# A convolution block on eight cores: x in two transfers, and the first bias as a vector

## The chip, the cores and the metric

The kernel is one program that runs on all 8 cores of one Trainium2 chip at the same time. Each core has TensorE (matrix products), VectorE and ScalarE (elementwise work and functions), GpSimd, and SyncE, which here only issues transfers (DMA) between the chip's memory (HBM) and the core's SBUF. Products go to PSUM, 8 banks of 128 partitions. The engines run on their own and wait for each other by semaphores. Four images are split over eight cores, half an image each, without traffic between cores. The metric is the time of one execution in microseconds of the slowest core.

## The reference

x has the shape (4, 32, 48, 48), in 32-bit floats. Two blocks follow each other; all of the change lies in the first two lines of the first one.

```python
# block 0: b, c, h, w = 4, 32, 48, 48
x = gelu(ln2d(conv1x1(inp, p1_w, p1_b), n1_g, n1_b))      # <- the change is here
# ln2d: (x - mean over channels) / sqrt(var over channels + 1e-6) * g + b
x_cnn, attn_in = split(x, 2)                              # 16 channels each
x_cnn = gelu(dwconv3x3(x_cnn, dw_w, dw_b)); ch_ia = sigmoid(mlp(mean of x_cnn))
attn = channel attention of attn_in (1x1 and 3x3 depthwise qkv, 8 heads, v scaled by ch_ia)
x_cnn = sigmoid(mlp(attn)) * conv1x1(x_cnn, pc_w, pc_b)
y = gelu(conv1x1(concat(x_cnn, attn), cat_w, cat_b)) + inp
f = conv1x1(ln2d(y, n2_g, n2_b), f1_w, f1_b)
x = conv1x1(f[:, :32] * f[:, 32:], f2_w, f2_b) + y
# block 1: layer norm, projection, depthwise conv and a gated state term in four
# orientations of the image, averaged; then layer norm and a two-layer MLP, each with a shortcut
```

Both layer norms run over the 32 channels of one pixel.

## The kernel before, in words

Each core holds its image with partition = (column phase, channel), 4 phases of 32 channels, and 48 rows of 12 columns, 576 values per partition. The work on it is done in two halves of 288 columns, called c = 0 and 1 in the code. The kernel is written engine by engine: each engine's block lists its instructions in the order in which they run, and semaphores (`wait_ge`, `then_inc`) join them. No planner or scheduler moves anything.

The opening is what the change touches. SyncE issues seven transfers one behind the other (L278): the small weights pack_a, x (pack_x, 288 KB), then pack_b, pack_q, pack_r, pack_d and pack_c, larger packs of weights for later stages. TensorE keeps its clock up with products of an idle tile whose result nobody reads (`keep_warm`, L304; the table `WARM` in L232 says how many stand at each place). When pack_a is there, it multiplies the weight of the first 1x1 convolution with the centring matrix (I - 1/32, L315). VectorE spreads the result over the block diagonal as w_p1 (L823). The bias goes through the same centring: TensorE multiplies center32 with p1_b repeated over 288 columns (L319), once for each half, and leaves the sum open in the bank. The x products (L324) add to it, so that the bank holds the convolution with its bias, less the mean over channels. Each 32-bit product shows as two records of TensorE in the trace, so two products are "x4".

ScalarE squares each half (L646), TensorE averages the squares over the channels (`variance`, L308), ScalarE takes the logarithm of both halves at once (L648) and the exponential of minus half of it (L650), and then loads the table of Gelu (L651). VectorE multiplies the centred halves by that factor (L826), ScalarE applies scale, bias and Gelu and writes xb (L654), VectorE and ScalarE make the shifted copy xa (L830, L658) and complete xb (L832). TensorE meanwhile runs 4 idle products, three that prepare the biases of a later convolution (L333, which wait for pack_b through GpSimd, L1038) and 9 more idle products. It then waits for xa, xb and pack_q and starts the first 3x3 convolution (L348), behind which the rest of the kernel follows.

## Time and profile before

| what | value |
|---|---|
| time, median of 3 runs | 85.86 us (85.86 to 86.01) |
| the profiled execution's own time | 86.08 us |
| its span on the slowest core (core 1) | 84.3 us |
| spans of the eight cores | 83.1 to 84.3 us |
| busy, share of the span | TensorE 88%, its weight loads 59%, ScalarE 58%, VectorE 46%, GpSimd 8% |
| chain that ended last | TensorE 66%, ScalarE 19%, VectorE 7% |

The span runs from a core's first instruction to its last; the execution's own time has what lies around it as well. The chain that ended last is followed back from the last instruction, at each step to what released it, so its shares tell which engine's work the end hangs on. "Busy" tells only how much an engine did. The page is of core 1; each other core has its own timeline in the trace.

### The profile page before, as it was taken

To read this page: it belongs to the slowest core of one execution; us is meant where nothing else is said; L and a number is where in the kernel's file an instruction comes from. 1 tells how busy PE (TensorE), PEld (TensorE's weight loads), DVE (VectorE), ACT (ScalarE), POOL (GpSimd) and SP (SyncE) were. 2 spreads that over 40 slices of the span, in tenths; PEclk is the share of its full clock that TensorE was granted. 3 is DMA by queue.
4 is the path that set the end of the run, shared out by engine and by line. 5 is a ranking of instruction groups with operands and counts; after the bars stand their busy time and mean duration, and the time that the engine had idled before them with its cause. 6 is when DMAs were issued, how large, how long until landed. Compare 5 with 4: busy or idle time off the path is not lost.

```text
span 84.3 us, 1466 instructions; the slowest of 8 cores (83.1 to 84.3 us)
## 1 busy us (share of the span) xinstructions
PE 74.3 (88%) x584; PEld 49.7 (59%) x584; DVE 39.1 (46%) x101; ACT 48.6 (58%) x84; POOL 7.1 (8%) x16
## 2 busy tenths in 40 slices
PE   5999996986989779998999999999998999998640
PEld 5775895642767345446986776366734546786410
DVE  4400038946495404408960032558938950581230
ACT  6003695246974876579829136397198678704950
POOL 7006601920000000000000000000000000000000
PEclk9999999999999999999999999999999999999996
DMA  0979993000000000000019100000000000000002
GB/s 16 186 223 295 305 307 142 11 0 0 0 0 8 4 0 0 0 0 0 0 39 236 65 0 0 0 0 0 0 0 0 0 0 8 0 0 0 0 0 70
DMA packets 1574, 4.04 MB, mean 48 GB/s; under 512 B 336, under 2 KB 592, under 8 KB 1568
## 3 DMA queue, kind: packets, MB, share of 16 engines
q1 hardware_dynamic: 1568, 3.95, 16.9%
q8 instruction: 4, 0.07, 0.3%
q14 instruction: 2, 0.02, 0.1%
HBM read 3.11 MB, written 0.15 MB: 39 GB/s over the span
## 4 chain that ended last, share of the span: by engine, by line
PE 66%; ACT 19%; DVE 7%; issue 3%; ACTq 1%; DVEq 0%
PE ps L471 15%; PE ps L304 6%; PE ps L348 4%; PE ps L508 4%; PE ps L583 3%; PE ps L496 3%; PE ps L447 3%; PE ps L482 3%; PE ps L319 3%; PE ps L308 2%; PE ps L606 2%; PE ps L324 2%; PE ps L401 2%; ACT rs L638 2%; PE ps L490 2%
## 5 line engine op out<-in xcount | busy, mean ns | idle before, releaser
L471 PE MATMUL ps<-x_tok,pack_d_sb 128*128 128x288 f32 (+1 forms) x48 | 12.9, 422 | 0.0
L304 PE MATMUL ps<-idle 128*128 128x128 f32 x70 | 10.7, 302 | 1.0 <-DVE idle L803 1.0
L471 PEld LDWEIGHTS ps<-x_tok,pack_d_sb 128*128 128x128 f32 x48 | 8.8, 189 | 3.9 <-issue 1.2
L304 PEld LDWEIGHTS ps<-idle 128*128 128x128 f32 x70 | 9.8, 211 | 2.0 <-DVE idle L803 1.0
L348 PE MATMUL ps<-xa,pack_q_sb 128*32 128x288 f32 x48 | 6.5, 407 | 0.6 <-DVE xb L832 0.6
L965 DVE SCALAR_TENSOR_TENSOR yb<-xc,pack_c_sb,zs 128x576 f32<-128x576 f32 (+1 forms) x4 | 3.4, 841 | 7.8 <-ACT xc L724 7.8
L724 ACT ACTIVATE xc<-ps,pack_c_sb 128x576 f32<-128x576 f32 (+1 forms) x4 | 3.0, 762 | 6.3 <-PE ps L471 6.3
L348 PE MATMUL ps<-xb,pack_q_sb 128*32 128x288 f32 x48 | 6.4, 407 | 0.0
L308 PE MATMUL ps<-sq,mean 128*128 128x288 f32 x12 | 4.0, 435 | 0.7 <-ACT sq L700 0.6
L348 PEld LDWEIGHTS ps<-xa,pack_q_sb 128*32 128x32 f32 x48 | 2.9, 110 | 2.3 <-DVE xa L830 0.8
L826 DVE TENSOR_TENSOR tn<-ps,rs 128x288 f32<-128x288 f32 x2 | 0.8, 453 | 7.0 <-ACT rs L650 7.0
L508 PE MATMUL ps<-yb,pack_d_sb 128*128 128x288 f32 (+1 forms) x12 | 3.6, 425 | 0.4 <-ACT dt L732 0.3
L646 ACT ACTIVATE sq<-ps 128x288 f32<-128x288 f32 x2 | 0.8, 411 | 5.4 <-PE ps L324 5.4
L732 ACT ACTIVATE dt<-ps,pack_c_sb 128x576 f32<-128x576 f32 (+1 forms) x4 | 2.8, 758 | 1.9 <-PE ps L496 1.9
L308 PEld LDWEIGHTS ps<-sq,mean 128*128 128x128 f32 x12 | 1.9, 188 | 2.7 <-issue 1.5
L1006 DVE TENSOR_TENSOR od<-ps,rsd 128x576 f32<-128x576 f32 x2 | 1.5, 758 | 3.9 <-ACT rsd L750 3.9
L508 PEld LDWEIGHTS ps<-yb,pack_d_sb 128*128 128x128 f32 x12 | 2.1, 189 | 1.9 <-issue 1.4
L728 ACT ACTIVATE zs<-ps 128x576 f32<-128x576 f32 (+1 forms) x4 | 2.4, 676 | 1.1 <-PE ps L482 1.1
L736 ACT ACTIVATE sqs<-ps 128x576 f32<-128x576 f32 (+1 forms) x3 | 2.0, 664 | 1.3 <-PE ps L508 1.2
L902 DVE TENSOR_TENSOR tn<-ps,rs 128x288 f32<-128x288 f32 x2 | 0.9, 457 | 3.6 <-ACT rs L640 3.6
L348 PEld LDWEIGHTS ps<-xb,pack_q_sb 128*32 128x32 f32 x48 | 2.5, 110 | 0.0
L490 PE MATMUL ps<-xc,pack_c_sb 128*32 128x288 f32 (+1 forms) x32 | 2.4, 422 | 0.0
(201 smaller groups left out, 147.4 us busy)
## 6 DMA issues: line engine op xcount, KB each, us to landing
pack_r_sb<-pack_r SPq DMA_DIRECT2D x1, 966.5 KB, 10.3
pack_d_sb<-pack_d SPq DMA_DIRECT2D x1, 640.0 KB, 11.4
x_tok<-x_tok SPq DMA_DIRECT2D x3, 169.0 KB, 2.9
pack_q_sb<-pack_q SPq DMA_DIRECT2D x1, 408.0 KB, 6.0
pack_c_sb<-pack_c SPq DMA_DIRECT2D x1, 373.5 KB, 11.9
pack_b_sb<-pack_b SPq DMA_DIRECT2D x1, 330.0 KB, 4.9
pack_x_sb<-pack_x SPq DMA_DIRECT2D x1, 288.0 KB, 3.7
x_tok<-x_tok SPq DMA_DIRECT2D x1, 168.8 KB, 3.0
```

Of the source, the lines that this page charges most:

```text
L304: mm(ps[:, b, 0:P], idle[:], idle[:], start=True, stop=True)
L308: mm(bank(VAR_BANKS[c]), mean32[:], half(sq, c), start=True, stop=True).then_inc(var_ready, 1)
L319: mm(bank(CEN_BANKS[c]), center32[:], part("p1_b").broadcast_to([P, HALF]), start=True, stop=False)
L348: last = mm(bank(CONV_BANK[g], HALF, slice(C * t, C * (t + 1))), weights[:, k, a], (xb if a else xa)[:, HH * c + k:HH * (c + 1) + k, 0:G], ...
L447: mm(to[:, :, place], part("turn_back" if d in (1, 2) else "turn"), channels[:, :, place], start=True, stop=True).then_inc(turned[d], 1)
L471: last = mm(bank(2 * sl + i, COLS[kind]), w_conv[:, kind, k], window(x2_tok if kind else x1_tok, kind, dirs[i], k), start=(k == 0), stop=( ...
L482: last = mm(bank(2 * slots[kind] + i, COLS[kind], slice(DI * ph, DI * (ph + 1))), part("w_z")[Q4[col]], window_of_phase(d, kind, col), sta ...
L490: last = mm(bank(b, COLS[kind], Q4[d]), part(name), xc[:, 2 * kind + d // 2, d % 2, 0:COLS[kind]], start=True, stop=True)
L508: mm(bank(2 * sl + i, COLS[q // 2]), part("center64"), yb[:, q, i, 0:COLS[q // 2]], start=True, stop=True).then_inc(cenL_in, 1)
L724: fn(tiles(xc, q), slot(sl, q), ACT.Silu, bias=part("conv_b")).then_inc(xc_ready, 1)
L732: fn(tiles(dt, q), slot(sl, q), ACT.Softplus, bias=part("dt_b")).then_inc(dt_ready, 1)
L965: v.scalar_tensor_tensor(out=tiles(yb, q), in0=tiles(xc, q), scalar=part("D"), in1=tiles(zs, q), op0=ALU.mult, op1=ALU.mult).then_inc(g_re ...
```

## The change

x comes as two transfers, one for each half of the columns, each with its own semaphore, and the product of a half waits for that half only. The bias is centred by one product of one column into a bank that the variance uses later. VectorE copies it to a vector b_p1. The banks then hold the convolution without its bias; Square takes the vector as its bias (the helper `squares`, which was there for a later stage), and the normalisation adds it in the same instruction that multiplies. One more idle product stands ahead of the x products.

```diff
@@ tiles and banks
-        b_f, b_f2c, b_x1, b_1 = sb("b_f", [P, 2]), sb("b_f2c", [P, 1]), sb("b_x1", [P, 1]), sb("b_1", [P, 1])
+        b_p1, b_f, b_f2c, b_x1, b_1 = sb("b_p1", [P, 1]), sb("b_f", [P, 2]), sb("b_f2c", [P, 1]), sb("b_x1", [P, 1]), sb("b_1", [P, 1])
...
+        BIAS_BANK = VAR_BANKS[0]
...
-        WARM = (4, 1, 4, 9, 5, 6, 4, 3)
+        WARM = (4, 2, 4, 9, 5, 6, 4, 3)
...
-        loaded = {n: sem(n + "_loaded") for n in PACKS}
+        loaded = {n: sem(n + "_loaded") for n in PACKS if n != "pack_x"}
+        x_loaded = [sem(f"x{c}_loaded") for c in range(2)]
...
@@ def _(sp)
-            for n in ("pack_a", "pack_x", "pack_b", "pack_q", "pack_r", "pack_d", "pack_c"):
+            sp.dma_start(held["pack_a"][:], packs["pack_a"]).then_inc(loaded["pack_a"], 16)
+            for c in range(2):
+                sp.dma_start(half(x_in, c), half(packs["pack_x"], c)).then_inc(x_loaded[c], 16)
+            for n in ("pack_b", "pack_q", "pack_r", "pack_d", "pack_c"):
                 sp.dma_start(held[n][:], packs[n]).then_inc(loaded[n], 16)
@@ def _(pe)
             pe.wait_ge(center_ready, 1)
-            for c in range(2):
-                mm(bank(CEN_BANKS[c]), center32[:], part("p1_b").broadcast_to([P, HALF]), start=True, stop=False)
+            mm(ps[:, BIAS_BANK, 0:1], center32[:], part("p1_b"), start=True, stop=True).then_inc(p1_bias_in, 1)
             keep_warm(WARM[1], 7)
             pe.wait_ge(prep_taken, 1)
-            pe.wait_ge(loaded["pack_x"], 16)
-            for c in range(2):
-                mm(bank(CEN_BANKS[c]), w_p1[:], half(x_in, c), start=False, stop=True).then_inc(cen_ready, 1)
+            for c in range(2):
+                pe.wait_ge(x_loaded[c], 16)
+                mm(bank(CEN_BANKS[c]), w_p1[:], half(x_in, c), start=True, stop=True).then_inc(cen_ready, 1)
             pe.wait_ge(mean_ready, 1)
@@ def _(act)
             act.wait_ge(loaded["pack_a"], 16)
-            for c in range(2):
-                act.wait_ge(cen_ready, c + 1)
-                fn(half(sq, c), bank(CEN_BANKS[c]), ACT.Square).then_inc(sq_ready, 1)
+            act.wait_ge(p1_bias_ready, 1)
+            squares(cen_ready, b_p1[:])
             act.wait_ge(var_ready, 2)
@@ def _(dve)
             on_diagonal(w_p1, ps[:, PREP_BANK, 0:C]).then_inc(prep_taken, 1)
+            dve.wait_ge(p1_bias_in, 1)
+            v.tensor_copy(b_p1[:], ps[:, BIAS_BANK, 0:1]).then_inc(p1_bias_ready, 1)
+            dve.wait_ge(p1_bias_ready, 1)
             dve.wait_ge(rs_ready, 2)
             for c in range(2):
-                v.tensor_tensor(half(tn, c), bank(CEN_BANKS[c]), half(rs, c), ALU.mult).then_inc(tn_ready, 1)
+                v.scalar_tensor_tensor(out=half(tn, c), in0=bank(CEN_BANKS[c]), scalar=b_p1[:], in1=half(rs, c), op0=ALU.add,
+                                       op1=ALU.mult).then_inc(tn_ready, 1)
```

On TensorE, the opening before, from the small weight product to the squares' averages (ps is PSUM, center the centring matrix, w_p the spread weight w_p1, mean the averaging matrix):

```order
L315 MATMUL ps<-pack_a_sb 32x32 [waits pack_a_loaded]
L315 MATMUL ps<-pack_a_sb 32x32 x3
L319 MATMUL ps<-pack_a_sb,center 128x288 [waits center_ready]
L319 MATMUL ps<-pack_a_sb,center 128x288
L304 MATMUL ps<-idle 128x128
L324 MATMUL ps<-pack_x_sb,w_p 128x288 [waits pack_x_loaded,prep_taken]
L324 MATMUL ps<-pack_x_sb,w_p 128x288
L308 MATMUL ps<-sq,mean 128x288 [waits sq_ready,mean_ready]
L308 MATMUL ps<-sq,mean 128x288 [waits sq_ready]
```

And now, at the same place:

```order
L320 MATMUL ps<-pack_a_sb 32x32 [waits pack_a_loaded]
L320 MATMUL ps<-pack_a_sb 32x32 x3
L323 MATMUL ps<-pack_a_sb,center 128x1 [waits center_ready]
L309 MATMUL ps<-idle 128x128 x2
L328 MATMUL ps<-pack_x_sb,w_p 128x288 [waits x0_loaded,prep_taken]
L328 MATMUL ps<-pack_x_sb,w_p 128x288 [waits x1_loaded]
L313 MATMUL ps<-sq,mean 128x288 [waits sq_ready,mean_ready]
L313 MATMUL ps<-sq,mean 128x288 [waits sq_ready]
```

The two bias products of 288 columns are one of 1 column, the idle product ahead of x is two, and the second x product has a wait of its own.

On SyncE, the transfers of the opening before (partitions x 32-bit columns):

```order
L279 DMA pack_a_sb<-pack_a 128x69
L279 DMA pack_x_sb<-pack_x 128x576
L279 DMA pack_b_sb<-pack_b 80x1056
L279 DMA pack_q_sb<-pack_q 128x816
L279 DMA pack_r_sb<-pack_r 128x1933
L279 DMA pack_d_sb<-pack_d 128x1280
L279 DMA pack_c_sb<-pack_c 128x747
```

And now:

```order
L280 DMA pack_a_sb<-pack_a 128x69
L282 DMA pack_x_sb<-pack_x 128x288 x2
L284 DMA pack_b_sb<-pack_b 80x1056
L284 DMA pack_q_sb<-pack_q 128x816
L284 DMA pack_r_sb<-pack_r 128x1933
L284 DMA pack_d_sb<-pack_d 128x1280
L284 DMA pack_c_sb<-pack_c 128x747
```

x is two transfers of 288 columns each, and each of the five packs behind it is issued one place later.

## Rows read from the trace of the kernel before

**Rows 1.** Cores: time from first to last instruction, mean granted clock.

```profile
core 1: 84.3 us, clock 0.990
core 2: 83.1 us, clock 0.998
...
core 7: 84.2 us, clock 0.998
```

**Rows 2.** Timeline of TensorE, core 2: start, duration, line, tiles, records, idle before.

```profile
3.30 1.73 PE L319 MATMUL ps<-pack_a_sb,center 128*128 128x288 f32 x4
...
5.45 1.21 PE L324 MATMUL ps<-pack_x_sb,w_p 128*128 128x288 f32 x4 [0.20 <-DMA pack_x_sb<-pack_x]
...
13.04 0.44 PE L348 MATMUL ps<-xa,pack_q_sb 128*32 128x288 f32 x2 [0.64 <-DVE xb L832]
```

**Rows 3.** The same view, core 1.

```profile
1.04 2.07 PE L304 MATMUL ps<-idle 128*128 128x128 f32 x8 [1.04 <-DVE idle L803]
...
3.30 2.29 PE L319 MATMUL ps<-pack_a_sb,center 128*128 128x288 f32 x4
...
5.81 1.99 PE L324 MATMUL ps<-pack_x_sb,w_p 128*128 128x288 f32 x4
...
11.24 2.17 PE L304 MATMUL ps<-idle 128*128 128x128 f32 x18
14.05 0.44 PE L348 MATMUL ps<-xa,pack_q_sb 128*32 128x288 f32 x2 [0.64 <-DVE xb L832]
```

**Rows 4.** The same view, core 7.

```profile
6.47 1.21 PE L324 MATMUL ps<-pack_x_sb,w_p 128*128 128x288 f32 x4 [0.73 <-DMA pack_x_sb<-pack_x]
...
14.06 0.44 PE L348 MATMUL ps<-xa,pack_q_sb 128*32 128x288 f32 x2 [0.64 <-DVE xb L832]
```

**Rows 5.** Chain of waits, core 1: start, duration, what.

```profile
7.80 1.27 PE ps L308 x4
...
9.15 0.75 ACT rs L648
...
10.69 1.28 ACT L651
...
13.50 0.46 DVE xb L832
```

**Rows 6.** The page: granted clock in 40 slices, tenths of full speed.

```profile
PEclk9999999999999999999999999999999999999996
```

**Rows 7.** Transfers, core 1: size, microseconds from issue to landing.

```profile
pack_x_sb<-pack_x SPq DMA_DIRECT2D x1, 288.0 KB, 3.7
```

**Rows 8.** Transfers, core 7.

```profile
pack_x_sb<-pack_x SPq DMA_DIRECT2D x1, 288.0 KB, 5.2
```

**Rows 9.** Timeline of SyncE's queue, core 1.

```profile
1.16 0.41 SPq L279 DMA_DIRECT2D pack_x_sb<-pack_x  x1
1.63 0.42 SPq L279 DMA_DIRECT2D pack_b_sb<-pack_b  x1
```

**Rows 10.** Timeline of ScalarE, core 1.

```profile
7.08 0.41 ACT L646 ACTIVATE sq<-ps 128x288 f32<-128x288 f32 x1 [5.08 <-PE ps L324]
7.84 0.41 ACT L646 ACTIVATE sq<-ps 128x288 f32<-128x288 f32 x1 [0.35 <-PE ps L324]
```

**Rows 11.** Timeline of ScalarE, core 7.

```profile
7.30 0.83 ACT L646 ACTIVATE sq<-ps 128x288 f32<-128x288 f32 x2 [5.29 <-PE ps L324]
9.16 0.74 ACT L648 ACTIVATE rs<-ps,pack_a_sb 128x576 f32<-128x576 f32 x1 [1.03 <-PE ps L308]
```

**Rows 12.** Single lines, core 1: durations in ns (min/median/max), first and last start.

```profile
L646 ACT ACTIVATE sq<-ps x2: 411/411/411, 7.1 to 7.8; 128x288 f32<-128x288 f32 x2
...
L633 ACT ACTIVATE sq<-ps,b_f2c x2: 501/501/501, 35.7 to 36.6; 128x288 f32<-128x288 f32 x2
...
L826 DVE TENSOR_TENSOR tn<-ps,rs x2: 448/453/458, 10.7 to 11.1; 128x288 f32<-128x288 f32 x2
...
L917 DVE SCALAR_TENSOR_TENSOR xn<-ps,b_f2c,rs x2: 510/514/519, 38.1 to 39.0; 128x288 f32<-128x288 f32 x2
```

More of the change, by code:

```diff
@@ L239, in build @@
         stored = sem("stored")
-        (idle_ready, zeroed, masked, center_ready, mean_ready, xg_ready, moved, left_ready, small_ready, w1g_ready, prep_ready, prep_taken,
+        (idle_ready, zeroed, masked, center_ready, p1_bias_in, p1_bias_ready, mean_ready, xg_ready, moved, left_ready, small_ready, w1g_ready, prep_ready, prep_taken,
          cen_ready, sq_ready, var_ready) = map(sem, [
-            "idle_ready", "zeroed", "masked", "center_ready", "mean_ready", "xg_ready", "moved", "left_ready", "small_ready", "w1g_ready",
+            "idle_ready", "zeroed", "masked", "center_ready", "p1_bias_in", "p1_bias_ready", "mean_ready", "xg_ready", "moved", "left_ready", "small_ready", "w1g_ready",
             "prep_ready", "prep_taken", "cen_ready", "sq_ready", "var_ready"])
```

## The prediction

> **What bounds the kernel now.** I read the cores first: eight spans from 83.1 to 84.3 us [rows 1], and the time of a run is that of the slowest, so the question is what makes core 1 slower than core 2. I then put next to each other the start of the first convolution product (L348) on each core: 13.04 on core 2 [rows 2], 14.05 on core 1 [rows 3], 14.06 on core 7 [rows 4]. Taken off their spans these leave 70.1, 70.2 and 70.1 us. So everything behind that product is the same on all cores, and what one core gains ahead of it its span gains in full. The prediction is therefore one of the start of L348 on the worst of eight cores.
>
> The chain of waits on core 1 [rows 5] goes there without a hole: TensorE with the bias products (L319), warm-up and the x products (L324), then the variance products (L308, 1.27), then ScalarE and VectorE until xb is there at 13.96. TensorE's own next work, the 18 filler records of L304, ends at 13.41, and it then waits 0.64 us for VectorE [rows 3]. So from the squares on, ScalarE and VectorE set the pace, with 0.64 us of slack on TensorE.
>
> Why do the cores differ? The granted clock of the page reads 9 tenths or more in all of these slices [rows 6], but the records tell of two rates. The four records of L324 take 1.21 us on core 2 and 1.99 on core 1, those of L319 1.73 on core 2 and 2.29 on core 1 [rows 2, 3]. So TensorE starts at its lower level (1.2 GHz) and reaches the higher (2.4 GHz) inside L319 on core 2 (0.56 us saved, so 0.56 us ahead of its end: about 4.4), before L324 on core 7, which has 1.21 too [rows 4], and only at the end of L324 on core 1, at about 7.5 (at the lower level throughout it would have taken about 2.2). Core 1 had started its first warm-up products at 1.04 [rows 3], with work from then on. Two kinds of core make the maximum: one that warms late (core 1; there x has landed at 1.16 + 3.7 = 4.86, 0.95 ahead of L324, which TensorE starts at 5.81 when its bias products are done), and one whose x is late (core 7: landed at 1.16 + 5.2 = 6.4, TensorE idle for 0.73 before L324) [rows 3, 4, 7 to 9].
>
> **The change part by part, on a core that warms late.** Removed: two products of 288 columns for the bias, 2.29 us [rows 3], of which the last 0.2 is a drain that the next product overlaps. Added: one product of one column, and one more warm-up product, two records. A product of one column is bound from below by nothing and from above by one with 288 columns, 1.1 us (half of 2.29). What it can't hide is its two weight loads, so I take 0.5. Two warm-up products at the lower level are four records; eight took 2.07 at 1.04 [rows 3], so four take about 1.0. TensorE is free for x at 3.30 + 0.5 + 1.0 = 4.8 instead of 5.81.
>
> The first half of x: its transfer is issued at 1.16 as before and is half as long. From below it can land as the whole did at best, from above as the whole did at worst, 4.86 on core 1 and 6.4 on core 7 [rows 7, 8]. I take 4.9, so the first half starts at 5.0. The first Square began 1.27 after the start of L324 (5.81 to 7.08) [rows 3, 10], so now at 6.27. The second half needs its own transfer, issued 0.47 later (1.63, where pack_b stood [rows 9]), behind the same bytes as before. I take the old landing, 4.9 to 5.4, and TensorE comes to it at 6.0, about 1.0 after the first. The second Square then starts at 6.27 + 1.0 = 7.3 (before 7.84 [rows 10]).
>
> Square with a vector as bias: 501 ns against 411 [rows 12], so it ends at 7.8 instead of 8.25. Core 7 shows what follows a second Square that TensorE meets at its upper level: two in 0.83 from 7.30, end 8.13, Ln at 9.16, which is 1.03 later [rows 11]. So Ln starts at 8.8 instead of 9.15 [rows 5], **0.35 us earlier**. Behind it, normalisation in one scalar_tensor_tensor costs 514 ns against 453 [rows 12], two of them 0.12 us. Both old ones lie beside ScalarE's table load, which the chain passes through without waiting for VectorE (Exp, load, Gelu in one row); 1.28 us of load covers 1.03 us of VectorE. Without that cover it would cost 0.06 on the first half. The vector copy b_p1 (one column) is done near 4.2 and nobody waits for it: the Square that needs it starts at 6.27.
>
> On a core with late x (core 7) the second product starts as before at 6.47, but alone: its Square starts 0.83 later at 7.3 and ends at 7.8 instead of 8.13, **0.33 earlier** if the second transfer lands when the whole did.
>
> What moves on the queues: pack_b, pack_q, pack_r, pack_d and pack_c are each issued 0.47 later, behind the same number of bytes. L333 waits for pack_b through GpSimd, and 2 us of filler stand behind it, so up to 0.6 us of lateness is lost in the slack of 0.64. The filler itself starts 0.35 earlier too. I put this at zero, and at 0.2 if all of the 0.47 arrives and the slack has shrunk.
>
> The sum is made against the profiled execution: 86.08 us, of which 84.3 are its span and 1.8 lie around it. 86.08 − 0.35 = 85.73. That execution stands 0.22 above the median of the runs, 85.86, so the forecast for the median is **85.5 us**.
>
> One rule bears on the transfer. On core 1 the 288 KB of x landed 3.7 us after issue, on core 7 5.2 us [rows 7, 8]. The Trainium skill ("DMA: Bandwidth & Descriptors", section "Anatomy of one DMA") gives a transfer a fixed 2.0 us and its bytes over 436 GB/s on top, with the advice to batch. By that estimate x would be whole 2.7 us after issue, the split would gain nothing, and only the bias products would count, with a start at 4.8 and 0.55 instead of 0.35. The landings here are 1.0 to 2.5 us above that estimate, so the measurement decides.
>
> **The rivals.** (a) *The higher clock comes later: slower.* On these cores the rise came while TensorE had work without a pause. Now between 3.4 and 5.0 stand a product of one column, which keeps the array nearly empty, and perhaps a wait for x, as core 2 had one of 0.20 and core 7 one of 0.73 after their rise [rows 2, 4]. A core that misses its rise there stays at 1.2 GHz. For it: the squares still end at 7.8, but the variance products, ready from 7.0 on, take 2.2 us like L319's four records at the lower level instead of 1.27 [rows 3, 5], so Ln is at 9.2 as before and the gain is gone. Next, TensorE still has 4.4 us of filler and bias work (from the end of L308 at 9.0 to 13.41) [rows 3, 5], which costs half a microsecond more for each microsecond at the lower level. The rises lie 3.1 us apart (4.4 on core 2, 7.5 on core 1); if a core like core 1 is thrown back by as much as that, to 10.6, it has some 1.7 us of it at the lower level, so the filler ends at 13.4 + 0.85 = 14.25, past the 14.05 of before: +0.2 us, 86.1. From a rise at about 10.3 on it costs; with a late x as well, +0.4, 86.3. For it speaks that the slowest of eight counts and one such core is enough; against it, that TensorE is busy again from 4.8 on. The Trainium skill ("TensorE: Matmul & The Clock Gate", section "What's actually happening") says that "the default state is throttled, and activity releases the throttle"; the trace agrees, as each core shown starts at the lower level.
>
> (b) *The rise is moved on some cores, but not past 10.3, or the second half of x is late: no change.* The first is (a) up to Ln, 9.15, hence 14.05. The second: by the whole 0.47 of its issue, core 7's second product would start at 6.94, its Square begin at 7.77 and end at 8.27, and Ln be at 9.30, 0.14 later than before. Either gives 85.8 to 86.0. For it speaks that landings scatter from 4.9 to 6.4 already; against it, that bytes and not issues seem to set them.
>
> (c) *The first half lands before 4.8 on all cores that matter:* then 0.55, 85.3.
>
> **How the numbers follow.** Forecast 0.36, (c) 0.10, (b) 0.32, (a) 0.22. What can be told from no change here is about 0.2%, 0.17 us. Of the forecast's and (c)'s cases, 0.46, nearly all are faster, and a few of (b) too; of (a) a fifth is too small to tell. That makes 0.47 faster, 0.34 no change, 0.19 slower. The forecast's own range is 85.3 to 85.7; with the other cases, 85.2 to 86.2.
>
> **What would show it.** Right: on the worst core L324 starts near 5.0 with the clock still low, the two Squares take 0.50 each and the second ends by 7.8, Ln is near 8.8 and L348 starts near 13.7; TensorE still waits before L348; the span less that start stays 70.2. Wrong: L308 and the filler behind it in records of twice their former length on some core (a); a wait for the second half of x after 6.5 (b); a distance from L348 to the end that isn't 70.2, which would mean that the later packs or a tighter VectorE cost something that I put at nothing.

## The result and the profile after

The changed kernel takes 86.67 us (median of 6 runs, 86.34 to 87.02), the kernel before on the same chip 86.01 us (85.86 to 86.14). The ratio is 1.0084, with a 95% interval of 1.0056 to 1.0111: slower, where 85.5 us and a gain were forecast. 86.67 also lies outside the range given, 85.2 to 86.2. Some executions are slower by 1.5% and more, with one die behind the other or with a single late core; the ratios and their intervals leave these out, the medians do not.

| | before | after |
|---|---|---|
| profiled execution, its span | 86.08 us, 84.3 us (core 1) | 86.60 us, 84.8 us (core 6) |
| first conv product, worst core | 14.06 | 14.50 |
| span less that start, eight cores | 70.1 to 70.3 | 70.3 to 70.4 |
| TensorE reaches its upper level, median core and last core | 5.9 and 7.5 | 8.9 and 10.0 |

The last line is the time at which the trace's own record of the granted clock begins, on each core with the upper level. The durations of the products give the same time to 0.1 us or so: a record of 288 columns takes 0.69 us at the lower level and 0.41 at the upper one, and the change lies where the rise is recorded. Each core has its own rise: 4.3 to 7.5 us on the eight cores before, 7.1 to 10.0 after. The cores of the page after:

```profile
core 0: 84.6 us, clock 1.000
...
core 3: 83.9 us, clock 0.995
...
core 6: 84.8 us, clock 1.000
core 7: 83.8 us, clock 0.991
```

Every span is 83.8 us or more, where the fastest core had 83.1 before [rows 1]. So this is not one core's bad luck. TensorE on core 6 (start, duration, line, tiles, records, idle before), beside [rows 3]:

```profile
3.31 0.59 PE L323 MATMUL ps<-pack_a_sb,center 128*128 128x1 f32 x2
3.75 1.20 PE L309 MATMUL ps<-idle 128*128 128x128 f32 x4
5.18 2.26 PE L328 MATMUL ps<-pack_x_sb,w_p 128*128 128x288 f32 x4 [0.23 <-DMA pack_x_sb<-pack_x]
7.25 2.26 PE L313 MATMUL ps<-sq,mean 128*128 128x288 f32 x4
9.30 1.40 PE L309 MATMUL ps<-idle 128*128 128x128 f32 x8
...
11.99 2.17 PE L309 MATMUL ps<-idle 128*128 128x128 f32 x18
14.50 0.44 PE L352 MATMUL ps<-xa,pack_q_sb 128*32 128x288 f32 x2 [0.34 <-DVE xb L839]
```

The bias product is short and x starts at 5.18, 0.63 earlier than on core 1 before. But the x products and the variance products take 2.26 us each. At the upper level the same four records take 1.21 (L324 on core 2 [rows 2]). The filler behind them takes 1.40 instead of 1.05, which puts the rise at 9.3 + 2 × 0.35 = 10.0, as the record of the clock has it. TensorE still waits 0.34 us for VectorE before L352, so the delay did not come through the filler. It came through the variance products, for which ScalarE waits. On core 1 before, these and the Ln behind them (the Squares are in [rows 10]):

```profile
7.64 1.42 PE L308 MATMUL ps<-sq,mean 128*128 128x288 f32 x4
9.15 0.74 ACT L648 ACTIVATE rs<-ps,pack_a_sb 128x576 f32<-128x576 f32 x1 [0.90 <-PE ps L308]
```

And ScalarE on core 6 after:

```profile
6.61 0.50 ACT L637 ACTIVATE sq<-ps,b_p 128x288 f32<-128x288 f32 x1 [4.61 <-PE ps L328]
7.48 0.50 ACT L637 ACTIVATE sq<-ps,b_p 128x288 f32<-128x288 f32 x1 [0.37 <-PE ps L328]
9.61 0.74 ACT L651 ACTIVATE rs<-ps,pack_a_sb 128x576 f32<-128x576 f32 x1 [1.63 <-PE ps L313]
```

The second Square ends at 7.98, earlier than before, and then ScalarE waits 1.63 us for the variance where it waited 0.90. Ln starts at 9.61 instead of 9.15. The chain of waits of core 6 (start, duration, what) says the same, with the transfer of x now in it:

```profile
1.16 3.89 DMA pack_x_sb<-pack_x
5.05 0.14 issue
5.18 2.26 PE ps L328 x4
7.44 2.08 PE ps L313 x4
...
9.61 0.75 ACT rs L651
```

The second difference is later, on all cores alike. VectorE on core 0, before:

```profile
24.78 0.51 DVE L879 TENSOR_SCALAR cm<-ps,pack_r_sb 128x288 f32<-128x288 f32 x1
...
26.16 0.53 DVE L894 SCALAR_TENSOR_TENSOR cm<-sp_ia,cm 128x144 f32<-128x144 f32 x2 [0.34 <-ACT sp_ia L692]
28.06 0.94 DVE L899 TENSOR_TENSOR y<-cgl,pack_x_sb 128x288 f32<-128x288 f32 x2 [1.38 <-ACT cgl L695]
```

and after:

```profile
25.13 0.51 DVE L886 TENSOR_SCALAR cm<-ps,pack_r_sb 128x288 f32<-128x288 f32 x1
...
26.50 0.76 DVE L901 SCALAR_TENSOR_TENSOR cm<-sp_ia,cm 128x144 f32<-128x144 f32 x2 [0.34 <-ACT sp_ia L695]
28.64 0.94 DVE L906 TENSOR_TENSOR y<-cgl,pack_x_sb 128x288 f32<-128x288 f32 x2 [1.38 <-ACT cgl L698]
```

From cm to y it is 28.06 − 24.78 = 3.28 us before and 28.64 − 25.13 = 3.51 after. The pair of instructions that finishes cm spans 0.76 instead of 0.53, in code that the change does not touch. It is 3.28 on each core before and 3.50 to 3.52 on each core after.

So there are two prices: +0.44 at the first conv product of the worst core, and +0.23 in this stretch, of which some 0.15 is seen in the span less the conv start (70.2 before for the median core, 70.35 after). They sum to 0.6 to 0.7. The medians differ by 0.66. The two profiled executions differ by 0.52, as core 1 before happened to have one of the longer remainders of its eight.

### The profile page after: what moved, and what is told of

Same layout as the page of the kernel before. It is cut to its first block, busy times and chain, and to the rows that moved or that the text cites. A ratio compares the mean times of both kernels' runs of the same rounds, so it can differ in the third digit from the quotient of the medians.

```text
span 84.8 us, 1469 instructions; the slowest of 8 cores (83.8 to 84.8 us)
## 1 busy us (share of the span) xinstructions
PE 74.9 (88%) x584; PEld 50.3 (59%) x584; DVE 39.0 (46%) x102; ACT 48.8 (58%) x84; POOL 7.1 (8%) x16
## 4 chain that ended last, share of the span: by engine, by line
PE 60%; ACT 19%; DVE 8%; DMA 5%; issue 4%; ACTq 1%; SPq 0%; DVEq 0%
PE ps L475 15%; DMA pack_x_sb<-pack_x 5%; PE ps L352 4%; PE ps L512 4%; PE ps L587 3%; PE ps L313 3%; PE ps L309 3%; PE ps L500 3%; PE ps L451 3%; PE ps L486 3%; PE ps L328 3%; PE ps L610 2%; ACT rs L642 2%; PE ps L494 2%; ACT rs L644 2%
## 5 line engine op out<-in xcount | busy, mean ns | idle before, releaser
L475 PE MATMUL ps<-x_tok,pack_d_sb 128*128 128x288 f32 (+1 forms) x48 | 12.9, 422 | 0.0
L309 PE MATMUL ps<-idle 128*128 128x128 f32 x72 | 11.6, 314 | 1.0 <-DVE idle L806 1.0
L309 PEld LDWEIGHTS ps<-idle 128*128 128x128 f32 x72 | 10.6, 223 | 1.9 <-DVE idle L806 1.0
L352 PE MATMUL ps<-xa,pack_q_sb 128*32 128x288 f32 x48 | 6.5, 407 | 0.3 <-DVE xb L839 0.3
L352 PE MATMUL ps<-xb,pack_q_sb 128*32 128x288 f32 x48 | 6.4, 407 | 0.0
L313 PE MATMUL ps<-sq,mean 128*128 128x288 f32 x12 | 4.9, 526 | 0.7 <-ACT sq L703 0.6
L832 DVE SCALAR_TENSOR_TENSOR tn<-ps,b_p,rs 128x288 f32<-128x288 f32 x2 | 0.9, 512 | 7.2 <-ACT rs L653 7.2
L313 PEld LDWEIGHTS ps<-sq,mean 128*128 128x128 f32 x12 | 2.4, 229 | 2.7 <-issue 1.6
L352 PEld LDWEIGHTS ps<-xa,pack_q_sb 128*32 128x32 f32 x48 | 2.9, 110 | 2.0 <-DVE xa L837 0.5
L637 ACT ACTIVATE sq<-ps,b_p 128x288 f32<-128x288 f32 x2 | 1.0, 501 | 5.0 <-PE ps L328 5.0
L909 DVE TENSOR_TENSOR tn<-ps,rs 128x288 f32<-128x288 f32 x2 | 0.9, 458 | 3.6 <-ACT rs L644 3.6
L328 PE MATMUL ps<-pack_x_sb,w_p 128*128 128x288 f32 x4 | 2.3, 720 | 0.2 <-DMA pack_x_sb<-pack_x 0.2
L352 PEld LDWEIGHTS ps<-xb,pack_q_sb 128*32 128x32 f32 x48 | 2.5, 110 | 0.0
```

The lines of the kernel that those rows point to most:

```text
L309: mm(ps[:, b, 0:P], idle[:], idle[:], start=True, stop=True)
L313: mm(bank(VAR_BANKS[c]), mean32[:], half(sq, c), start=True, stop=True).then_inc(var_ready, 1)
L328: mm(bank(CEN_BANKS[c]), w_p1[:], half(x_in, c), start=True, stop=True).then_inc(cen_ready, 1)
L352: last = mm(bank(CONV_BANK[g], HALF, slice(C * t, C * (t + 1))), weights[:, k, a], (xb if a else xa)[:, HH * c + k:HH * (c + 1) + k, 0:G], ...
L475: last = mm(bank(2 * sl + i, COLS[kind]), w_conv[:, kind, k], window(x2_tok if kind else x1_tok, kind, dirs[i], k), start=(k == 0), stop=( ...
```

## The experiments

**The table.** All ratios are against the kernel before on the same chip. The sets of runs were measured on different chips, so kernels of different sets are compared by their ratios. "Light" is the product of one column, "dense" one or two of 288. "Rise" is the time at which TensorE reaches the upper level, for the median core and the last core. "Conv" is the first conv product of the worst core, "cm to y" the stretch just shown, all from one profiled execution of eight cores.

| run | bias, x, copy of b_p1 | time, us | ratio (95%) | rise | conv | cm to y |
|---|---|---|---|---|---|---|
| after | light, split, VectorE | 86.67 | 1.0084 (1.0056 to 1.0111) | 8.9, 10.0 | 14.5 | 3.51 |
| e1_dense | dense vector, split, VectorE | 86.30 | 1.0029 (1.0015 to 1.0043) | 6.1, 7.7 | 14.3 | 3.5 |
| e2_split | as before, split, none | 85.97 | 0.9996 (0.9982 to 1.0010) | 5.6, 7.3 | 13.9 | 3.28 |
| e3_bias | light, whole, VectorE | 87.69 | 1.0174 (1.0141 to 1.0208) | 9.8, 11.8 | 15.2 | 3.5 |
| e4_tiles | small tiles, split, VectorE | 86.45 | 1.0032 (1.0001 to 1.0064) | 7.1, 7.3 | 13.8 | 3.5 |
| e5_fill | light and filler, split, VectorE | 87.26 | 1.0138 (1.0113 to 1.0164) | 8.1, 9.8 | 15.1 | 3.5 |
| e6_vector | dense vector, whole, VectorE | 86.45 | 1.0059 (1.0034 to 1.0084) | 5.3, 6.7 | 14.1 | 3.5 |
| e7_tiles5 | as e4, more warm-up | 86.53 | 1.0080 (1.0047 to 1.0114) | 5.1, 6.5 | 13.7 | 3.5 |
| e8_light | as before, less warm-up | 86.72 | 1.0056 (1.0031 to 1.0082) | 7.4, 9.2 | 14.8 | 3.28 |
| e9_extra | as before, one more copy | 86.51 | 1.0054 (1.0034 to 1.0073) | 6.4, 10.5 | 15.8 | 3.52 |
| e10_actcopy | dense vector, split, ScalarE | 86.08 | 1.0003 (0.9987 to 1.0019) | 5.8, 7.7 | 14.3 | 3.28 |
| e11_one | one dense, split, ScalarE | 85.72 | 0.9965 (0.9952 to 0.9978) | 5.5, 7.5 | 13.8 | 3.28 |
| e12_one5 | one dense, split, ScalarE | 85.65 | 0.9959 (0.9944 to 0.9975) | 5.6, 7.5 | 13.9 | 3.28 |
| e13_after_act | light, split, ScalarE | 86.45 | 1.0068 (1.0045 to 1.0092) | 7.7, 8.8 | 14.2 | 3.28 |
| e14_one5_whole | one dense, whole, ScalarE | 87.44 | 1.0182 (1.0135 to 1.0230) | 9.7, 13.0 | 16.4 | 3.28 |

**e1_dense: the bias product dense again.** Everything else of the change stays. The result of the second product is the one used.

```diff
-        WARM = (4, 2, 4, 9, 5, 6, 4, 3)
+        WARM = (4, 1, 4, 9, 5, 6, 4, 3)
...
-            mm(ps[:, BIAS_BANK, 0:1], center32[:], part("p1_b"), start=True, stop=True).then_inc(p1_bias_in, 1)
+            for _ in range(2):
+                last = mm(bank(BIAS_BANK), center32[:], part("p1_b").broadcast_to([P, HALF]), start=True, stop=True)
+            last.then_inc(p1_bias_in, 1)
```

> The kernel after, but with the bias product made as heavy as it was: two products of 288 columns into the bank of which VectorE copies one column, and one idle product behind them, as before. Split transfer, vector bias in Square and normalisation stay. Clock theory (the higher clock comes late because TensorE is light between 3.3 and 5.2 us): rises back between 4.3 and 7.7 us on the eight cores, L308's four records 1.2 to 1.5 us, first convolution product at 14.1 at the latest, time 86.0 (85.8 to 86.2). Rival, the transfers or the vector form of the bias cost the time: stays at 86.6, the first convolution product at 14.3 to 14.6 in spite of an early rise.

The rises went back from 8.9 to 6.1 us (median core), and the loss from 0.84% to 0.29%. The 86.30 lies above the 85.8 to 86.2 expected: the 0.29% that stayed isn't in the rises, which are nearly those of before.

**e2_split: the split alone**, in the kernel before.

```diff
-            for n in ("pack_a", "pack_x", "pack_b", "pack_q", "pack_r", "pack_d", "pack_c"):
+            sp.dma_start(held["pack_a"][:], packs["pack_a"]).then_inc(loaded["pack_a"], 16)
+            for c in range(2):
+                sp.dma_start(half(x_in, c), half(packs["pack_x"], c)).then_inc(x_loaded[c], 16)
+            for n in ("pack_b", "pack_q", "pack_r", "pack_d", "pack_c"):
                 sp.dma_start(held[n][:], packs[n]).then_inc(loaded[n], 16)
...
-            pe.wait_ge(loaded["pack_x"], 16)
-            for c in range(2):
+            for c in range(2):
+                pe.wait_ge(x_loaded[c], 16)
```

> The kernel before with x in two transfers, each half's product waiting for its own, and nothing else. Clock theory: TensorE's work up to x is that of before, so rises stay at 4.3 to 7.7 and the time is 86.0 or up to 0.2 below, since a core with late x starts its first half earlier. Rival, the five packs behind x or the second half come later: 86.3 to 86.7.

No difference: with the old bias products a core whose rise is late is not free before 5.81, and by then x is mostly there. The later issue of the five packs costs nothing either.

**e3_bias: the change without the split.** x is one transfer again, with one wait.

```diff
-            sp.dma_start(held["pack_a"][:], packs["pack_a"]).then_inc(loaded["pack_a"], 16)
-            for c in range(2):
-                sp.dma_start(half(x_in, c), half(packs["pack_x"], c)).then_inc(x_loaded[c], 16)
-            for n in ("pack_b", "pack_q", "pack_r", "pack_d", "pack_c"):
+            for n in ("pack_a", "pack_x", "pack_b", "pack_q", "pack_r", "pack_d", "pack_c"):
...
-            for c in range(2):
-                pe.wait_ge(x_loaded[c], 16)
+            pe.wait_ge(loaded["pack_x"], 16)
+            for c in range(2):
```

> The kernel after with x in one transfer; the one-column bias product, the two idle products and the vector bias stay. Clock theory: TensorE is light as in the kernel after and waits longer for x (landing near 5.3), so the rises stay late (7 us and more) and the time is 86.7 to 87.1. Rival, the split costs the time: 86.0.

87.69 us is the slowest of the first group, and above the 86.7 to 87.1 expected. TensorE on core 4:

```profile
3.75 1.20 PE L305 MATMUL ps<-idle 128*128 128x128 f32 x4
5.88 2.26 PE L324 MATMUL ps<-pack_x_sb,w_p 128*128 128x288 f32 x4 [0.92 <-DMA pack_x_sb<-pack_x]
7.94 2.26 PE L309 MATMUL ps<-sq,mean 128*128 128x288 f32 x4
```

The wait for x is 0.92 here, where core 6 after had 0.23, and the rises reach 11.8. So beside the light product the split helps, by 0.9% (1.0174 to 1.0084).

**e4_tiles: the bias by four 32x32 products of one column** beside the small weight products, and filler in place of the pause.

```diff
-        WARM = (4, 2, 4, 9, 5, 6, 4, 3)
+        WARM = (4, 4, 4, 9, 5, 6, 4, 3)
...
-            pe.wait_ge(center_ready, 1)
-            mm(ps[:, BIAS_BANK, 0:1], center32[:], part("p1_b"), start=True, stop=True).then_inc(p1_bias_in, 1)
+            for r in range(R):
+                last = mm(ps[Q4[r], BIAS_BANK, 0:1], part("center")[Q4[r]], part("p1_b")[Q4[r]], start=True, stop=True)
+            last.then_inc(p1_bias_in, 1)
```

> The kernel after, but the bias is centred by four products of 32x32 weights with one column right behind those of the weight (0.1 us instead of 0.45), and four idle products instead of two stand ahead of x, so that TensorE works densely from 3.4 to 5.1 us. Clock theory: rises mostly back before 7.7 us, the x products start at 5.1 to 5.3, Ln by 8.9 on the worst core and the time 85.7 (85.5 to 86.0). If only the wait for x or the 0.2 us gap ahead of the weight products decides, the rises stay at 7 and more and the time is 86.4 or more. Rival, transfers or vector bias: 86.6.

The last rise is at 7.3, x starts near 5.2, and the conv start of the worst core is 13.8, 0.25 earlier than before. Yet 86.45 us is 0.3% above the kernel before, just clear of noise, and above the 85.5 to 86.0 expected. The profiled execution has a span of 84.1 us and a time of 86.51, so 2.4 us lie outside the span, where the kernel before has 1.8. I have no explanation for these.

**e5_fill: no pause ahead of x, the light product kept.** One edit of the kernel after, three filler products more ahead of x.

```diff
-        WARM = (4, 2, 4, 9, 5, 6, 4, 3)
+        WARM = (4, 5, 4, 9, 5, 6, 4, 3)
```

> The kernel after with five idle products ahead of x instead of two, so that TensorE works without a pause from 3.75 to 5.9 us and only the stretch of the one-column bias product (3.3 to 3.75) is light. If the light bias product alone delays the clock: rises at 7 us and more, x products from 5.9 at the lower level, Ln at 9.9 and more, time 86.9 to 87.3. If the pause ahead of x (up to 0.4 us in the kernel after) was the larger part: rises mostly between 4.5 and 7.7, time 86.2 to 86.4 as in the run with dense bias products.

TensorE on core 0:

```profile
3.31 0.59 PE L323 MATMUL ps<-pack_a_sb,center 128*128 128x1 f32 x2
3.75 2.48 PE L309 MATMUL ps<-idle 128*128 128x128 f32 x10
6.03 2.13 PE L328 MATMUL ps<-pack_x_sb,w_p 128*128 128x288 f32 x4
7.96 2.11 PE L313 MATMUL ps<-sq,mean 128*128 128x288 f32 x4
```

No row has idle time ahead of it, and x and nearly all of the variance still run at the lower level on this core, the last of the eight to rise (9.8). Of TensorE's work in the opening before, only the two bias products are gone; the product of one column and idle products stand in their place. The rise is at 8.1 us on the median core, against 6.1 in e1_dense. Idle products in place of a product of 288 columns don't do that by themselves, as e11_one below shows, so what is left is the light product. The time, 87.26, is above that of the changed kernel because x now waits for the filler until 6.03.

**e6_vector: the vector alone**, with the bias as two dense products, x whole, in the kernel before. ScalarE and VectorE are as in the kernel after; the diff shows TensorE's bias products only.

```diff
-            for c in range(2):
-                mm(bank(CEN_BANKS[c]), center32[:], part("p1_b").broadcast_to([P, HALF]), start=True, stop=False)
+            for _ in range(2):
+                last = mm(bank(BIAS_BANK), center32[:], part("p1_b").broadcast_to([P, HALF]), start=True, stop=True)
+            last.then_inc(p1_bias_in, 1)
```

> The kernel before with the bias as a vector in Square and normalisation, x in one transfer, and two bias products of 288 columns and one idle product kept, so that TensorE's work is that of before. It prices the vector form by itself. Theory: two Squares of 0.50 instead of 0.41 us on the way to the variance, so 0.1 to 0.2 us, ratio 1.001 to 1.003, equal to that of the run which had the split as well (1.0029). If it is the same as before, the split in that run cost the 0.25 us after all.

The rises are no later than before (5.3 and 6.7) and the kernel is 0.6% slower all the same, above the 0.1 to 0.3% expected. The Squares take 0.50 instead of 0.41 us, and cm to y takes 3.5 us. These two make 0.3 us of the 0.5; the rest is within the interval and stays open.

**e7_tiles5: e4_tiles with one warm-up product more**, in the opening.

```diff
-        WARM = (4, 4, 4, 9, 5, 6, 4, 3)
+        WARM = (5, 4, 4, 9, 5, 6, 4, 3)
```

> The kernel with the bias centred by four small products and four idle products ahead of x, and one more idle product in the opening, so that TensorE has no gap between its first products (end at 2.9) and the weight products (3.04). Theory: the rises come earlier again, some below 5.5, none above 7.7; the small products start about 0.15 later and x with them at 5.4. Worst core's Ln near 9.0, time 85.8 to 86.1. Rival, that gap does not matter: as without it, 86.3 to 86.5, with single cores past 85 us.

86.53 us, ratio 1.0080 (1.0047 to 1.0114), above the 85.8 to 86.1 expected. The rises came as expected (5.1 and 6.5), and again the trace looks better than the time: conv starts of 12.9 to 13.7 and a longest span of 84.3 in the profiled execution, which was the fastest of the twelve at 86.03. In the others the longest span is 84.2 to 85.6, and 1.7 to 2.8 us lie outside it. So an early rise alone did not make these two kernels fast, and why stays open.

**e8_light: less warm-up in the kernel before**, and nothing else.

```diff
-        WARM = (4, 1, 4, 9, 5, 6, 4, 3)
+        WARM = (2, 1, 4, 9, 5, 6, 4, 3)
```

> The kernel before with two idle products at the very start instead of four and no other change: TensorE idles from about 2.1 to 3.04 us. Nothing of x, bias or transfers is touched. Clock theory: this alone moves the rises later, to 7 us and more on some or all cores, L308 runs in part at the lower level, and the time is 86.3 to 86.9 with the first convolution product at 14.3 to 14.7 on the worst core. Rival, the clock's rise is not what sets the time: 86.0.

The clock by itself costs: 0.56%, within what was expected. On core 7:

```profile
2.82 2.29 PE L319 MATMUL ps<-pack_a_sb,center 128*128 128x288 f32 x4
4.90 0.63 PE L304 MATMUL ps<-idle 128*128 128x128 f32 x2
6.12 2.26 PE L324 MATMUL ps<-pack_x_sb,w_p 128*128 128x288 f32 x4 [0.58 <-DMA pack_x_sb<-pack_x]
8.17 1.65 PE L308 MATMUL ps<-sq,mean 128*128 128x288 f32 x4
```

TensorE does the bias earlier and would be free earlier. The rises come at 7.4 and 9.2 instead of 5.9 and 7.5, conv on the worst core at 14.8, and the span less that start is 70.1 to 70.2, as before. On this core x is late as well, by 0.3 us; core 2, with x at 5.87 and the rise at 8.8, still has conv at 14.44.

**e9_extra: one more VectorE instruction in the kernel before**, whose result nobody reads, and a wait for it. The copy reads pack_a, where the one of the kernel after reads PSUM.

```diff
...
+            v.tensor_copy(b_p1[:], part("p1_b")).then_inc(p1_bias_ready, 1)
+            dve.wait_ge(p1_bias_ready, 1)
```

> The kernel before with one idle copy of one column more on VectorE, at the place where the kernel after copies the bias (VectorE is idle there, nobody needs the copy). In every kernel with the vector bias the stretch from the product with prob (cm, near 24.8 us) to y takes 3.51 us instead of 3.28, because the second half of the cm product on VectorE starts 0.22 us late. Theory A (the place of an instruction in VectorE's stream decides, not the bias itself): the 0.23 us appears here too, the stretch behind the first convolution product is 70.35 instead of 70.15 us and the time 86.2 (ratio 1.002 to 1.003). Theory B (it hangs on the new form of normalisation or on the bank): 70.15 us and 86.0.

It costs 0.5%, twice the 0.2 to 0.3% expected. VectorE on core 0:

```profile
24.92 0.51 DVE L881 TENSOR_SCALAR cm<-ps,pack_r_sb 128x288 f32<-128x288 f32 x1
...
26.29 0.31 DVE L896 SCALAR_TENSOR_TENSOR cm<-sp_ia,cm 128x144 f32<-128x144 f32 x1 [0.34 <-ACT sp_ia L692]
26.75 0.31 DVE L896 SCALAR_TENSOR_TENSOR cm<-sp_ia,cm 128x144 f32<-128x144 f32 x1 [0.15 <-issue]
28.44 0.94 DVE L901 TENSOR_TENSOR y<-cgl,pack_x_sb 128x288 f32<-128x288 f32 x2 [1.38 <-ACT cgl L695]
```

The second half of cm waits for nothing that the profile shows ("issue"), 23 us behind the added instruction (near 3.7). cm to y is 3.52, on all eight cores to 0.01, so the stretch came as theory A has it. The interval of the ratio is 0.3 to 0.6 us, though, and the stretch accounts for 0.23 of that; the rest is not explained. The profiled execution took 87.95 us, with x late on core 7 (landed 5.5 us after issue, conv at 15.8); it is not in the ratio.

**e10_actcopy: e1_dense with the copy of b_p1 on ScalarE.**

```diff
+            act.wait_ge(p1_bias_in, 1)
+            fn(b_p1[:], ps[:, BIAS_BANK, 0:1], ACT.Copy).then_inc(p1_bias_ready, 1)
...
-            dve.wait_ge(p1_bias_in, 1)
-            v.tensor_copy(b_p1[:], ps[:, BIAS_BANK, 0:1]).then_inc(p1_bias_ready, 1)
```

> The run with dense bias products, split transfer and vector bias, but the copy of the bias column stands on ScalarE instead of VectorE, so that VectorE's stream has as many instructions as before. Theory A: the stretch from cm to y is back at 3.28 us and the distance from the first convolution product to the end at 70.15, time 86.05 (0.2 below the 86.3 of that run); what remains against the kernel before is the price of the longer Square, 0.1 us. Theory B: 3.51, 70.35 and 86.3.

86.30 falls to 86.08 us, cm to y to 3.28, and the span less the conv start to 70.1 or 70.2, as expected. The stall that e9_extra brings in is gone, though the same vector is copied, by another engine. VectorE's wait for the copy has stayed, so the wait alone does not bring the stall; the instruction does. The times are of different chips, and the intervals of the two ratios just overlap; the stretch is the surer evidence.

**e11_one and e12_one5: one dense bias product** in place of two. e11 is e10_actcopy with WARM (4, 2) and this edit, e12 the same with WARM (5, 1).

```diff
-            for _ in range(2):
-                last = mm(bank(BIAS_BANK), center32[:], part("p1_b").broadcast_to([P, HALF]), start=True, stop=True)
-            last.then_inc(p1_bias_in, 1)
+            mm(bank(BIAS_BANK), center32[:], part("p1_b").broadcast_to([P, HALF]), start=True, stop=True).then_inc(p1_bias_in, 1)
```

> As the run with the copy on ScalarE, but with one bias product of 288 columns instead of two and two idle products instead of one: TensorE works densely, and x's products start at 5.3 instead of 5.81. Clock theory: rises stay between 4.3 and 7.7 us, since nothing in TensorE's work is light; the first convolution product is at 13.75 at the latest on a core with x in time, and the time 85.7 to 85.9. If a short wait for x is enough to delay the clock: rises at 8 and more on the cores that wait, 86.3 and more.

> As the run with one bias product of 288 columns, but the second of the two idle products stands in the opening, where it fills the gap of 0.15 us ahead of the small weight products; x's products start at 5.1 to 5.2. Expected: rises from 3.9 to 7.6, the time like that of its neighbour or 0.1 below, 85.6 to 85.9; if waits for x near 5.2 now come into the time in which the clock is still low, single executions above 86.3.

Both came as expected and beat both kernels: 85.72 and 85.65 us, 0.35% and 0.41% below the one before. The worst core of e12_one5, core 4:

```profile
3.73 1.33 PE L323 MATMUL ps<-pack_a_sb,center 128*128 128x288 f32 x2
4.85 0.63 PE L309 MATMUL ps<-idle 128*128 128x128 f32 x2
5.28 2.27 PE L328 MATMUL ps<-pack_x_sb,w_p 128*128 128x288 f32 x4
7.38 1.52 PE L313 MATMUL ps<-sq,mean 128*128 128x288 f32 x4
```

x starts at 5.28, half a microsecond earlier than on core 1 before, and the rise, at 7.4, comes no later. (The 1.52 of L313 is at the upper level throughout; it has the wait for the second Square in it.)

**e13_after_act: the changed kernel with the copy on ScalarE**, the edit of e10_actcopy made in the kernel after. Its diff is that of e10_actcopy.

> The changed kernel with one difference: the copy of b_p1 to bf16 is made by ScalarE and not by VectorE. Bias, split of x and filler are those of the changed kernel. Theory (two costs): the later rise of TensorE's clock costs 0.4 us on the worst core (layer norm's Ln at 9.6, first conv product at 14.5), and the extra VectorE instruction a further 0.23 us in the stretch from the channel mixture's mean to y. Then this kernel has that stretch at 3.28 us, the remainder after the first conv product at 70.15, records that reach the upper rate at 7 to 10 us, and a time of 86.35 to 86.5, ratio about 1.0045. Rival (one cost): the whole slowdown hangs on the clock, and the stall on VectorE is absorbed elsewhere: 86.6 to 86.7, ratio 1.008.

(The expectation speaks of bf16; the copy is of 32-bit floats, as everything here.) The stretch is at 3.28 and the remainder at 70.1, as the theory of two costs has it, with the rises still late (7.7 and 8.8). The time, 86.45, lies 0.22 under that of the changed kernel. But it was measured beside another set of runs of before, and the intervals of the ratios 1.0068 and 1.0084 overlap. The theory's ratio of 1.0045 is at the very end of the interval. So the trace shows the stall gone, and the share of the clock in the time is 0.4 to 0.6 us, no closer.

This run also makes the cleanest pair of all. It differs from e11_one in the bias product alone, one column against 288, and both were measured on one chip. Core 5 of e11_one, its worst, and then core 4 of e13_after_act, which has conv at 14.21:

```profile
5.28 2.19 PE L328 MATMUL ps<-pack_x_sb,w_p 128*128 128x288 f32 x4
7.26 1.55 PE L313 MATMUL ps<-sq,mean 128*128 128x288 f32 x4
```

```profile
5.25 2.26 PE L328 MATMUL ps<-pack_x_sb,w_p 128*128 128x288 f32 x4 [0.30 <-DMA pack_x_sb<-pack_x]
7.30 1.91 PE L313 MATMUL ps<-sq,mean 128*128 128x288 f32 x4
```

With one column the rises are at 7.7 and 8.8 instead of 5.5 and 7.5, conv on the worst core at 14.2 instead of 13.8, and the ratio is 1.0068 instead of 0.9965, with intervals far apart.

**e14_one5_whole: e12_one5 with x as one transfer**, the edit of e3_bias made in e12_one5.

> The fastest variant so far (bias as a vector, copy of b_p1 on ScalarE, one dense bias product, filler 5 and 1) with one difference: x comes as one transfer. Theory: once TensorE's early work is dense, the split is what lets the centring start before all of x is there; the first Square then goes from about 7.1 to 7.1 to 7.5, and the first conv product of the worst core is 0.2 to 0.4 us later than with two transfers, 85.85 to 86.05. Rival: the split is worth nothing on the worst core, since its x lands no later whole than in two halves, and the gain of the fast variant is that of the dense start and the vector: 85.6 to 85.75, same as with two transfers.

Neither expectation held: 87.44 us, 1.8 us over e12_one5, and five of the eight cores have their rise at 9.6 or later. The worst core, core 7:

```profile
6.89 2.26 PE L324 MATMUL ps<-pack_x_sb,w_p 128*128 128x288 f32 x4 [1.40 <-DMA pack_x_sb<-pack_x]
8.94 2.25 PE L309 MATMUL ps<-sq,mean 128*128 128x288 f32 x4
10.98 1.92 PE L305 MATMUL ps<-idle 128*128 128x128 f32 x8
12.69 1.79 PE L333 MATMUL ps<-pack_b_sb 73*128 73x288 f32 x6
```

x landed 5.6 us after its issue on this core, TensorE stood 1.40 us idle while its clock was still low, and the rise came at 13.0. Here the filler is late as well, and price and pause add up. This execution took 88.34 us; in each of the other five the slowest core had a span of 85.2 to 86.5.

## Why the prediction was wrong, point by point

**The span less the conv start is the same on all cores: right in form.** On every kernel measured the cores agree to 0.3 us. But it was taken to be 70.2 afterwards too, and it is 70.3 to 70.4.

**x starts at 5.0: right.** The eight cores after start L328 at 4.75 to 5.25. The first half of x and the product of one column (0.45 us from its start to the next, for 0.5) were sized well.

**The first Square at 6.27, the second to end at 7.8: 0.34 and 0.18 late.** On core 6 they start at 6.61 and 7.48, and the second ends at 7.98. x itself starts at 5.18 and not at 5.0. From there to the first Square it is 1.43 us and not the 1.27 taken from core 1 before, as the x products now come after a pause: their first record takes 0.82 us where the others take 0.69.

**Ln 1.03 us after the second Square: this is the step that failed.** It was read off core 7 [rows 11], where the variance products run at the upper level. The forecast carried the clock of before over to an opening in which a dense 2.29 us had been replaced by a product of one column, filler and a wait. After, Ln comes 1.63 us behind the Square (7.98 to 9.61): TensorE begins the variance at 7.25, when the x products let it, and needs 2.26. The start is 0.39 earlier than on core 1 before (7.64) and the duration 0.84 longer than its 1.42, which makes 0.45 of the 0.46 by which Ln is later than before. So the clock that the forecast left where it was is what was missing from the sum: Ln came at 9.61 where 8.8 was forecast.

**Rival (a) named this mechanism and priced it badly.** It gave one late core in eight a chance of 0.22. The median of the eight moved by 3.0 us. It put Ln at 9.2, because it had the variance products start at 7.0, and looked for the cost in the filler, of which nothing is left over here: it ends at 14.16 and L352 waits until 14.50. e8_light shows that a later rise slows the kernel, and e1_dense and the pair e11_one and e13_after_act that the dense product brings the rise back. The rival named both a light product and a wait for x. e5_fill tells them apart: without any pause ahead of x the rises are at 8.1 and 9.8, so the light product is enough. A pause does it too: e14_one5_whole, which differs from e12_one5 in the split alone, has a dense product and waits for x, and its rises are at 9.7 and 13.0.

**"The vector copy costs nothing": failed.** The argument was that nobody waits for its result, which is true. Its price is 0.23 us at another place, by being there: e9_extra has it with a copy that has no reader, e10_actcopy and e13_after_act are without it. It was not among the rivals, but the prediction had named the sign, a distance from L348 to the end that isn't 70.2.

**The split gains 0.35 us together with the freed TensorE: right only once the rest is put right.** What it is worth hangs on what stands before it: nothing in e2_split, 0.9% between e3_bias and the kernel after, 2.2% between e14_one5_whole and e12_one5. The 0.3% between e6_vector and e1_dense is not clear of noise. In the six kernels profiled with x whole it landed 2.8 to 5.6 us after its issue on the 48 cores; in the ten with two halves the first half landed after 2.2 to 4.2 us, and the second, issued 0.47 later, after 3.0 to 5.1. So the split takes the late end off for the first half, and the late end is what the slowest of eight cores is made of. The Trainium skill ("DMA: Bandwidth & Descriptors", section "Anatomy of one DMA") has a fixed 2.0 us and the bytes over 436 GB/s, for transfers that GpSimd issues; here SyncE does, so the prediction used it more widely than it is stated. By that estimate a half would land 2.3 us and the whole 2.7 us after issue. The landings of the whole are 0.1 to 2.9 us above it, and it is this excess, more than the 0.3 between the two estimates, that the split changed.

**The other terms: right.** Square took 0.50 us with the vector. scalar_tensor_tensor took 0.51 and was hidden beside the table load as argued (Exp, load and Gelu follow each other in the chain as before). The later issue of the packs cost nothing (e2_split).

## What to carry to other kernels

In an opening where TensorE is still at its lower level, a product that is removed or made light is not only time saved. Work out the start of each stretch behind it once with the clock of before and once at the lower level throughout, and if the second is slower than the kernel before, keep the product dense: with the copy on ScalarE, one of 288 columns in place of two gave 0.35% (e11_one) where one of one column lost 0.7% (e13_after_act). A transfer whose late landings make the slowest of several cores can be worth splitting even if the mean core gains nothing. And an instruction with no reader isn't free: compare untouched stretches further down before calling it so, and try it on another engine.

## What the runs showed of the hardware that I had not expected

**A granted clock of 1.00 beside records at half rate.** Core 6 after, the stretch from 4 to 14 us (busy time and count by engine, then clock, DMA share, GB/s):

```profile
4.00:14.00 10.00, 9.77 (x44) 7.59 (x44) 1.69 (x6) 5.24 (x8) 2.68 (x4) 1.00 0.96 293
```

The column reads 1.00 over six microseconds in which the records had the durations of the lower level. The reason is in how it is counted and not in the chip: on this core the trace's record of the clock begins at 10.00, with the upper level, and what lies ahead of its first entry is taken as full. The same holds for the row of 9s in [rows 6] and for the mean clock of each core. In all 16 traces the first entry of each core is its rise, so there the durations of the records, or the time of that first entry, tell the clock, and the column does not.

**A stall of 0.22 us far behind the instruction that brings it.** One VectorE instruction near 4 us delays one half of cm near 26.8 us, on every core of the seven kernels that have it beside the changed one. The five with the copy on ScalarE keep VectorE's wait and don't have the stall. I read it as something that goes by the place in VectorE's stream of instructions, since a copy with no reader does it too; that is not shown, and what it is, no run shows.

**Being busy was not enough for the clock.** In e5_fill TensorE had work without a pause from 1.04 us on, as in the kernel before, and the rise still came 2.2 us later on the median core (8.1 for 5.9). The Trainium skill ("TensorE: Matmul & The Clock Gate", section "What's actually happening") says that activity releases the throttle. The traces agree in that a pause delays the rise (e8_light, 7.4), and e5_fill shows besides that the rise can come late without any pause. The runs don't tell why one product of 0.59 us does that.

**Time outside the span.** It is 1.7 to 1.9 us in every execution of the other kernels, and up to 2.5 and 2.8 in some of e4_tiles and e7_tiles5, which have in common four small products of one column. It wasn't settled.
